# Three changes to the stage between, and V leaving its bank by VectorE

## The diff under test

One more chunk runs in the first stage (13, not 12), two fewer in the last (11, not 13), so the stage between has 40 chunks, not 39. The ring of three bank pairs goes on to the end of that stage (`RING_END`). Column copies are made two chunks ahead, not one. The projection's bias and the high and low part of the first strip of the retention are computed inside the stage between, not behind it. V is taken from its bank by one VectorE addition of its bias into the staging buffer; before, ScalarE copied it and GpSimd added the bias there. The semaphore `qkv_taken` becomes `qk_taken`, and waits on V's bank go to `v_staged`. The SyncE program is the same.

```diff
--- before.py
+++ after.py
...
@@ -59,7 +59,9 @@
     XBUF = 6
     LAG_T, LAG_DOWN = 2, 3
 
-    ROWS_LAG = 4
+    ROWS_LAG = 3
+
+    CHUNKS_AHEAD = 5
     C_SLOTS = STRIPS + LAG_DOWN
 
     CHAIN1, CHAIN2 = 3 + 3 * NEWTON_STEPS, 3 + 3 * NEWTON_STEPS
...
@@ -80,7 +82,7 @@
     def last_slot(i):
 
         needed = next(s for s in range(STRIPS) if last_chunk_of(min(s + 3, STRIPS - 1)) >= i)
-        return max(min(needed, i - last_chunk_of(3) - 1), -1)
+        return max(min(needed, i - CHUNKS_AHEAD), -1)
 
     A_SCORES = {}
     for i in range(CHUNKS):
...
@@ -89,7 +91,7 @@
             A_SCORES[rows_slot(i)] = i
     A_VALUES = {s + 1: i for s, i in A_SCORES.items()}
 
-    RING_FIRST = len(A_SCORES)
+    RING_FIRST, RING_END = len(A_SCORES), LAST_PASS + CHUNKS_AHEAD
     C_SCORES = {}
     for i in range(CHUNKS):
         if last_slot(i) >= 0:
...
@@ -97,12 +99,16 @@
             C_SCORES[last_slot(i)] = LAST_PASS + i
     C_VALUES = {s + 1: i for s, i in C_SCORES.items()}
     BEFORE_C = [LAST_PASS + i for i in range(CHUNKS) if last_slot(i) < 0]
+    assert len(BEFORE_C) == CHUNKS_AHEAD
     C_VALUES[0] = BEFORE_C[-1]
     BETWEEN = list(range(RING_FIRST, LAST_PASS)) + BEFORE_C
 
     ON_ACT, ON_POOL = "scalar", "gpsimd"
     COPIES = {i: (ON_ACT if i % 3 == 2 else ON_POOL, ON_ACT) if i < 2 * CHUNKS else
               (ON_POOL, ON_ACT if i % 2 else ON_POOL) for i in range(FIRST_COL, LAST_PASS)}
+
+    FIRST_STRIP_AT = LAST_PASS + last_chunk_of(0) + 2
+    assert FIRST_STRIP_AT in BEFORE_C
 
     PENDING = [RING_FIRST - 1] if STRIPS in A_VALUES else []
     assert max(C_VALUES) < STRIPS
...
@@ -236,15 +242,18 @@
 
         def pair_slot(i, j):
 
-            return (2 * (i - RING_FIRST) + j) % 3 if RING_FIRST <= i < LAST_PASS else j
+            return (2 * (i - RING_FIRST) + j) % 3 if RING_FIRST <= i < RING_END else j
 
         def slot_users(i):
 
             mine = {pair_slot(i, 0), pair_slot(i, 1)}
             return max((2 * e + j for e in range(i) for j in range(2) if pair_slot(e, j) in mine), default=None)
 
+
+        LAST_OF_SLOT2 = max(2 * i + j for i in range(RING_FIRST, RING_END) for j in range(2) if pair_slot(i, j) == 2)
+
         def o_bank(i):
-            return t_bank if RING_FIRST <= i < LAST_PASS and i % 2 else o_one
+            return t_bank if RING_FIRST <= i < RING_END and i % 2 else o_one
 
         def summed(i):
             return i // CHUNKS % 2 == 1
...
@@ -426,11 +436,6 @@
 
             pool.wait_ge(setup_ready, 1)
 
-            def a_slot(b, s):
-                if in_image(s - 1):
-                    pool.wait_ge(qkv_taken, taken_no(b, s, 0))
-                    add_row(v_stage[:, (s - 1) % 2], v_stage[:, (s - 1) % 2], v_bias).then_inc(v_staged, 1)
-
             def copy_columns(b, i):
                 for j, who in enumerate(COPIES.get(i, ())):
                     if who == ON_POOL:
...
@@ -443,14 +448,20 @@
                     pool.tensor_tensor(lines(ret, i), by_line(o_part[i % 2]), lines(ret, i),
                                        ALU.add).then_inc(o_summed, 1)
 
+            def add_proj_bias(b, u):
+                pool.wait_ge(x2_in[u % XBUF], nth(b, u, XBUF, STRIPS))
+                add_row(x2[:, u % XBUF], x2[:, u % XBUF], proj_bias).then_inc(xb_done, 1)
+
+            def low_of_ret(b, u):
+                pool.wait_ge(ret_hi, strip_no(b, u) + 1)
+                pool.tensor_tensor(ret_t[:, 1], tokens(ret, u), ret_t[:, 0].bitcast(F32),
+                                   ALU.subtract).then_inc(ret_lo, 1)
+
             def c_slot(b, s):
                 u = s + 1
                 if in_image(u):
-                    pool.wait_ge(x2_in[u % XBUF], nth(b, u, XBUF, STRIPS))
-                    add_row(x2[:, u % XBUF], x2[:, u % XBUF], proj_bias).then_inc(xb_done, 1)
-                    pool.wait_ge(ret_hi, strip_no(b, u) + 1)
-                    pool.tensor_tensor(ret_t[:, 1], tokens(ret, u), ret_t[:, 0].bitcast(F32),
-                                       ALU.subtract).then_inc(ret_lo, 1)
+                    add_proj_bias(b, u)
+                    low_of_ret(b, u)
                 u = s - LAG_T
                 if in_image(u):
 
...
@@ -466,17 +477,16 @@
                                            ALU.subtract).then_inc(act_lo[half], 1)
 
             def image(b, more):
-                for s in range(2, STRIPS + 1):
-                    a_slot(b, s)
                 for i in BETWEEN:
-                    copy_columns(b, i + 1)
+                    copy_columns(b, i + 2)
                     if i > RING_FIRST:
                         add_direction(b, i - 1)
-                c_slot(b, -1)
-                last_stage(b, more, a_slot, c_slot)
-
-            for s in range(2):
-                a_slot(0, s)
+                    if i == LAST_PASS:
+                        add_proj_bias(b, 0)
+                    if i == FIRST_STRIP_AT:
+                        low_of_ret(b, 0)
+                last_stage(b, more, lambda b, s: None, c_slot)
+
             run_images(image, B)
 
         @block.tensor
...
@@ -524,9 +534,10 @@
                     pe.wait_ge(probs_done, b * 2 * CHUNKS_IMG + user + 1)
                 if RING_FIRST <= i <= FIRST_COL:
 
-                    pe.wait_ge(qkv_taken, taken_no(b, STRIPS, 0))
+                    pe.wait_ge(qk_taken, taken_no(b, STRIPS, 0))
+                    pe.wait_ge(v_staged, strip_no(b, STRIPS))
                 elif i < RING_FIRST:
-                    pe.wait_ge(qkv_taken, taken_no(b, last_strip_of(i), 1) + 1)
+                    pe.wait_ge(qk_taken, taken_no(b, last_strip_of(i), 1) + 1)
                 q, k = lines(q_img, i), lines(k_img, i)
                 if i in COPIES:
                     for engine in sorted(set(COPIES[i])):
...
@@ -543,7 +554,7 @@
                 pe.wait_ge(v_in[i % VBUF], nth(b, i, VBUF, CHUNKS_IMG))
                 if i:
 
-                    pe.wait_ge(o_taken, chunk_no(b, i) - (1 if RING_FIRST < i <= LAST_PASS else 0))
+                    pe.wait_ge(o_taken, chunk_no(b, i) - (1 if RING_FIRST < i < RING_END else 0))
                 pe.wait_ge(probs_done, (chunk_no(b, i) + 1) * 2)
                 o = o_bank(i)
                 for l in range(LINES):
...
@@ -558,20 +569,23 @@
                 return rot[j % 2] if s == 0 else rot[(3 * s + j + 1) % 2]
 
             def bank_free(b, s, j, first):
+
                 if s == 0 and j < 2:
                     if not first:
                         pe.wait_ge(gelu_done, up_no(b, 0, 0) - 1 + j)
                 elif (s, j) == (0, 2):
-                    pe.wait_ge(qkv_taken, taken_no(b, 0, 0) + 1)
-                elif (s, j) == (1, 0):
-                    pe.wait_ge(qkv_taken, taken_no(b, 0, 2) + 1)
+                    pe.wait_ge(qk_taken, taken_no(b, 0, 0) + 1)
                 elif (s, j) == (1, 1):
                     if first:
-                        pe.wait_ge(qkv_taken, taken_no(b, 0, 1) + 1)
+                        pe.wait_ge(qk_taken, taken_no(b, 0, 1) + 1)
                     else:
                         pe.wait_ge(final_done, strip_no(b, 0))
+                elif (s, j) == (1, 0) or j == 1:
+                    pe.wait_ge(v_staged, strip_no(b, s - 1) + 1)
+                elif j == 0:
+                    pe.wait_ge(qk_taken, taken_no(b, s - 1, 1) + 1)
                 else:
-                    pe.wait_ge(qkv_taken, taken_no(b, s, j) - 1)
+                    pe.wait_ge(qk_taken, taken_no(b, s, 0) + 1)
 
             def a_slot(b, s, first=False):
                 if in_image(s + 1):
...
@@ -604,7 +618,7 @@
             def down(b, u, after_k):
 
                 if after_k:
-                    pe.wait_ge(qkv_taken, taken_no(b + 1, 0, 1) + 1)
+                    pe.wait_ge(qk_taken, taken_no(b + 1, 0, 1) + 1)
                 else:
                     pe.wait_ge(gelu_done, up_no(b, u, 1) + 1)
                 for half in range(2):
...
@@ -622,6 +636,9 @@
             def c_slot(b, s, more):
                 if in_image(s):
                     pe.wait_ge(ret_lo, strip_no(b, s) + 1)
+                    if s == 0:
+
+                        pe.wait_ge(probs_done, b * 2 * CHUNKS_IMG + LAST_OF_SLOT2 + 1)
                     if s >= 3:
                         pe.wait_ge(gelu_done, up_no(b, s - 3, 0) + 1)
                     elif s:
...
@@ -637,7 +654,7 @@
                     if u:
                         pe.wait_ge(lo_done, t_no(b, 1, u - 1) + 1)
                     else:
-                        pe.wait_ge(o_taken, chunk_no(b, LAST_PASS))
+                        pe.wait_ge(o_taken, chunk_no(b, RING_END))
                     transposes(norm2[:, u % 3])
                 if s in C_VALUES:
                     values(b, C_VALUES[s])
...
@@ -663,9 +680,11 @@
             def image(b, more):
                 for s in range(2, STRIPS):
                     a_slot(b, s)
+                for i in PENDING:
+                    values(b, i)
                 for i in BETWEEN:
                     scores(b, i)
```

(34 more changed lines are left out.)

## What the kernel has to compute

```python
# x: (8, 80, 80, 256) float32; 8 heads of 32
h = layer_norm(x, ln1_g, ln1_b)
q, k, v = split(h @ qkv_w + qkv_b, 3, axis=-1)       # each by heads
out_h = einsum('bnhHw,bnHwc->bnhwc', einsum('bnhwc,bnHwc->bnhHw', q, k) * decay_h, v)
out_w = einsum('bnhwW,bnhWc->bnhwc', einsum('bnhwc,bnhWc->bnhwW', q, k) * decay_w, v)
x = x + (((out_h + out_w) * 0.5) @ proj_w + proj_b) * gamma
h = layer_norm(x, ln2_g, ln2_b)
return x + gelu(h @ ffn_w1 + ffn_b1) @ ffn_w2 + ffn_b2
```

## The kernel as it stood

| what | before |
|---|---|
| median of 3 runs (lowest to highest) | 3995.67 us (3971.26 to 4002.13) |
| the profiled execution, its time | 3985.66 us |
| its span | 3983.9 us |
| mean granted TensorE clock | 0.942 |
| TensorE matmul busy | 3680.3 us, 92% |
| VectorE busy | 2461.6 us, 62% |
| ScalarE busy | 2183.8 us, 55% |
| GpSimd busy | 2051.4 us, 51% |

### Its profile

How to read it: one execution, slowest core, us unless ns; L and a number is a source line. 1 busy time by engine, 2 the same in 40 slices (tenths; PEclk the granted TensorE clock), 3 DMA queues, 4 the chain that set the end, 5 groups by cost and what they waited for, 6 DMA issues and landing times.

```text
span 3983.9 us, 143605 instructions
## 1 busy us (share of the span) xinstructions
PE 3680.3 (92%) x61812; PEld 3457.4 (87%) x61812; DVE 2461.6 (62%) x7599; ACT 2183.8 (55%) x4346; POOL 2051.4 (51%) x1742
## 2 busy tenths in 40 slices
PE   6989999799997999989999899997999979999899
PEld 6878988699886999869988799886999869998799
DVE  4566655676556765567655676557665566655665
ACT  4545665456654566545665356654566545665355
POOL 1247832578225772257722577225772357723577
PEclk9989999899998999879998799998999889998799
DMA  3332223222233222322232222332223222232221
GB/s 98 100 89 68 79 79 98 84 70 77 83 94 91 68 72 91 90 85 71 72 94 88 81 71 71 94 91 79 77 74 96 88 80 74 70 103 84 76 74 57
DMA packets 436599, 326.89 MB, mean 82 GB/s; under 512 B 24576, under 2 KB 435456, under 8 KB 435968
## 3 DMA queue, kind: packets, MB, share of 16 engines
q1 hardware_dynamic: 435968, 317.70, 26.5%
HBM read 212.75 MB, written 104.86 MB: 80 GB/s over the span
## 4 chain that ended last, share of the span: by engine, by line
PE 82%; DVE 8%; ACT 3%; issue 3%; POOL 3%; DMA 1%; SPq 0%; ACTq 0%; DVEq 0%; POOLq 0%
PE ps L515 41%; PE ps L615 15%; PE ps L538 13%; PE ps L551 9%; DVE probs L880 5%; PE ps L507 4%; POOL img L443 1%; DMA v_chunk<-v_rows 1%; ACT img L769 1%; POOL cols L438 1%; POOL act_t L465 1%; DVE h_t L869 0%; ACT act_t L773 0%; ACT img L715 0%; DVE bn L803 0%
## 5 line engine op out<-in xcount | busy, mean ns | idle before, releaser
L880 DVE TENSOR_TENSOR probs<-ps,decay 80x800 f32<-80x800 f32 x1024 | 966.8, 977 | 363.2 <-PE ps L538 362.4
L425 POOL TENSOR_TENSOR shared<-shared,v_bias 128x512 f32<-128x512 f32 x200 | 258.2, 1291 | 1009.6 <-ACT shared L726 1009.6
L465 POOL TENSOR_TENSOR act_t<-img,act_t 128x512 fp32r<-128x512 f32 x400 | 517.1, 1293 | 408.6 <-ACT act_t L773 389.6
L769 ACT ACTIVATE img<-ps,up_bias 128x256 f32<-128x256 f32 x800 | 332.2, 466 | 663.7 <-PE ps L515 663.7
L615 PE MATMUL ps<-w_down,act_t 128*128 128x256 f32 x4800 | 624.3, 286 | 30.2 <-POOL act_t L465 21.3
L515 PE MATMUL ps<-h_t,w_qkv 128*128 128x256 f32 x4800 | 648.7, 288 | 3.6 <-ACT img L715 2.5
L869 DVE TENSOR_TENSOR h_t<-ps,h_t 128x512 fp32r<-128x512 f32 x400 | 276.2, 690 | 563.8 <-ACT h_t L680 563.2
L615 PEld LDWEIGHTS ps<-w_down,act_t 128*128 128x128 f32 x4800 | 586.0, 191 | 44.0 <-ACT img L769 24.8
L515 PEld LDWEIGHTS ps<-h_t,w_qkv 128*128 128x128 f32 x4800 | 594.2, 191 | 24.5 <-issue 13.8
L515 PE MATMUL ps<-h_t,w_up 128*128 128x256 f32 x4800 | 613.6, 284 | 1.4 <-DVE h_t L869 1.2
L551 PE MATMUL ps<-probs,v_chunk 80*32 80x80 f32 x20480 | 553.0, 260 | 48.4 <-issue 19.8
(11 more groups left out here) (70 smaller groups left out, 4883.2 us busy)
## 6 DMA issues: line engine op xcount, KB each, us to landing
v_chunk<-v_rows SPq DMA_DIRECT2D x512, 200.0 KB, 2.9
img<-in_x SPq DMA_DIRECT2D x232, 256.0 KB, 2.8
v_rows<-shared SPq DMA_DIRECT2D x200, 256.0 KB, 2.3
out<-img SPq DMA_DIRECT2D x200, 256.0 KB, 2.1
shared<-in_x SPq DMA_DIRECT2D x168, 256.0 KB, 3.0
img<-in_L_conv_ffn_w SPq DMA_DIRECT2D x2, 512.0 KB, 7.8
img<-in_L_conv_qkv_w SPq DMA_DIRECT2D x1, 768.0 KB, 6.0
img<-in_L_conv_proj_w SPq DMA_DIRECT2D x1, 256.0 KB, 6.7
```

The source lines that it names most:

```text
L425: return pool.tensor_tensor(dst, src, row[:, :].unsqueeze(1).broadcast_to([P, T, C]), ALU.add)
L465: pool.tensor_tensor(act_t[:, 1, ks], act_f[:, ks], act_t[:, 0, ks].bitcast(F32), ALU.subtract).then_inc(act_lo[half], 1)
L769: last = act.activation(act_f[:, k], rot[half][:, i * STRIP:(i + 1) * STRIP], ACT.Gelu, bias=up_bias[:, k:k + 1])
L880: dve.tensor_tensor(probs[:, i % 2, heads].rearrange("p e (l n) -> p e l n", l=LINES), pairs[pair_slot(i, j)][:, :, 0:CH].rearrange("p e ( ...
```

## Timing with the edit

Change in run time: -2.8%.

| what | before | after |
|---|---|---|
| median of 4 runs each (lowest to highest) | 3993.84 us (3971.26 to 4002.13) | 3874.52 us (3869.22 to 3887.51) |
| ratio, 95% interval | | 0.9715 (0.9668 to 0.9762) |
| the profiled execution: time, span | 3985.66 us, 3983.9 us | 3877.11 us, 3875.3 us |
| mean granted TensorE clock | 0.942 | 0.966 |

Timed again beside the experiments, the kernel before took 3986.59 us (median of 13 runs) and 3986.44 us (8 runs); against these the gain is 112 us. The page after: busy time by engine, and the granted clock in 40 slices.

A forecast was written before the change was run, and what follows sets the result against it. TensorE was taken to bound the kernel, with idle time at both ends of the stage between. Gains of 2.6, 4.2 and 1.8 us less a 0.9 loss made 7.7 us an image, 62 over eight: 3934 us, between 3902 and 3966.

The forecast's parts named there:

- The moved chunks and the longer ring of banks: Stage between: one chunk moved ahead saves 2.35 us, costs 0.96; two from the last stage lose 0.9; third bank pair gains 1.8.
- The waits at the seams: Entry into the stage between: gain 2.6 us an image; exit to the first projection: gain 4.2 us.
- the wait before the first projection: Exit of the stage between: 4.17 us wait for the retention's low part, all taken as gained by making it two chunks earlier.
- V's earlier exit: Entry into the stage between: one VectorE addition of about 0.69 us replaces two steps, so the fetch comes some 1.2 us sooner.
- a chunk moved into the first stage: Fills the gap at the entry: saves 2.35 us in the stage between, costs about 0.96 us of scores in the first stage.
- the third pair of banks: Last three chunks of the stage between: every 2.35 us instead of 2.96, a gain of 1.8 us an image.
- a chunk in the last stage: Costs two times about 0.96 us of full TensorE; two moved into the stage between at 2.35 lose 0.9 us an image.
- The column copies: Column chunks of the stage between: the forecast had no term for copying two chunks ahead, so zero gain.
- Its strongest way to a slower kernel: VectorE-bound stretches lower TensorE's clock; all 40 chunks at about 3.1 us lose 16 us an image, near 4060 us; slower: 0.03.

## Review

### Why the prediction was wrong

The main cause of what the forecast lacked is TensorE's granted clock. The forecast counted waits and moved chunks in the stage between (the 40 chunks of an image that run between its first and its last stage), 62 us in all, and these went nearly as it said. On top of them, with the same matmuls, the time at the lower of the clock's two levels (1.2 GHz, a granted clock of 0.5) fell from 464.6 to 262.9 us in the two traces. What that is worth can be estimated from runs of one and the same program: over 13 runs of the kernel before, 0.01 less of mean granted clock, which is some 80 us more at the lower level, went with some 17 us more of time (3970.93 us at 0.951, 4004.92 us at 0.934). Taken as the price of the clock, that is about 0.21 us for each microsecond at the lower level, and so some 43 us of the 119.

Three parts were undone alone in the changed kernel (3874.52 us). With the first projection's input made behind the stage between again it took 3922.7 us, 48 more; with the column copies one chunk ahead 3917.3 us, 43 more; with V on ScalarE and GpSimd 3894.81 us, 20 more. They come to 111 us, of the 119 (or of 112, against the 3986.59 us that the kernel before took when it was timed beside these runs). The differences are read between medians of runs that spread by 0.2 to 0.8%, so V's share above all is rough. The moved chunks and the longer ring of banks, forecast at some 18 us together, weren't undone alone, so the parts needn't simply add.

**The waits at the seams: right.** The forecast took 4.2 us an image off the wait before the first projection, at the exit of the stage between (the second seam); it is gone, and with that projection's input made late again it is back at 4.17 us. It took 3.6 us off the entry into that stage (the first seam), by V's earlier exit and by a chunk moved into the first stage, and the trace has 4.3; the 1.0 us that the moved chunk was to cost the first stage came to 0.1. Of the 3.6 us, V's earlier exit was taken as 1.2, 10 us in all; undone alone it cost 20, of which the trace shows 1.5 us an image at this seam and 0.7 us in the first three strips of the last stage. It took 1.8 us off the last chunks of the stage by the third pair of banks; the trace has 1.9. It priced a chunk in the last stage at 1.9 us; two fewer gave 3.8.

**The column copies: the step that failed.** The forecast gave no gain to copying two chunks ahead; its term was zero, without a reason given, and TensorE's waits for those copies are indeed small, some 10 us in the whole kernel before. With the copies alone put back to one chunk ahead, the changed kernel took 43 us more; with them alone moved to two ahead, the kernel before took 3954.86 us, 32 less. With one chunk ahead, the copy for chunk n stands in its engine's program behind the store (and on GpSimd the addition) of chunk n-3, though its buffer is free once the scores of chunk n-2 are done; with two ahead it stands in front of them. The late copies make small waits, and with them the clock spends 40.1 us an image of chunks 16 to 40 at its lower level, against 18.9 us. A chunk takes 3.17 us there, against 2.44 at the upper level.

That the clock passes most of this cost on is borne out by a sum. Over the whole trace the late copies put 450.2 us at the lower level, not 262.9; at the 0.21 us from above that is an estimated 39 us, and the waits for the copies are 8.5 us: together 48 of the 52 us between the two traces. Late copies with two useless matmuls added to each column chunk point the same way: the time at the lower level in chunks 16 to 40 fell to 2.0 us an image, and the kernel, with more to do, took 3904.16 us, 13 less than without them, which is within the noise of these runs. Why the lower level lasts so long once entered was not settled. In chunks 16 to 40 of the changed kernel TensorE's matmuls filled 98% of the time at the lower level and 79% at the upper.

**The clock stood only on the slower side of the forecast.** Its strongest way to a slower kernel was that all chunks run at the lower level; that the clock could rise wasn't priced. So the gain at the second seam was sized too small: without the wait, the first three strips of the last stage took 18.55 us an image, not 20.46. Filling the idle stretches of the kernel before with useless matmuls, with no wait taken away, gave the same 18.55 us there, and 17 us in all (3969.91 us). With the input made late again, those strips took 19.9 us, and 5.7 us of that at the lower level, not 1.7. So making the first projection's input early is worth 48 us, not the 34 us of its wait.

**A theory that fell.** After the result, the shorter seam seemed to explain the column chunks: the clock had fallen at the first seam in eight images of eight, and after the change in three. With useless matmuls in the seams of the kernel before, the clock stayed up over the first one in all eight images, and chunks 16 to 40 still took 66.5 us (67.1 before).

**The Trainium skill beside these rows.** "TensorE: Matmul & The Clock Gate", section "Part 1: The HAM clock gate", says that "the default state is throttled, and activity releases the throttle", with levels of 1.2 and 2.4 GHz. The traces agree: only the levels 0.5 and 1.0 occur, the same 40 score matmuls take 0.96 us at one and 1.57 at the other, and useless matmuls alone raised the mean clock from 0.943 to 0.989 in the kernel with late copies. In the Trainium skill, "VectorE: DVE Perf Modes", section "The TRN2 errata", gives an fp32 addition of two tensors as (N + 151) / 0.96 ns, without naming a bank of TensorE's results as an operand. Worked out for 512 elements that is an estimate of 691 ns; V's addition, which reads such a bank, took 690 ns here.

### What to carry to other kernels

In a stage where TensorE shares the pace with another engine, price a wait twice: by its own length, and by what the granted clock does after it. Compare the share of time at each clock level, and the time of one unit of work at each level, before you call a small wait harmless; here copies made one chunk later brought TensorE 8.5 us of waits and the kernel 43 us. Runs of one program that were granted different clocks give that second price from the record: here about 0.21 us for each microsecond at the lower level. Work that only fills TensorE's idle time can tell a cost of the clock from a cost of the delay where the idle time is long, as at the seams; inside the column chunks the added work took back nearly all that the clock gave, and the answer was within the noise.

### What the runs showed of the hardware

- The clock fell behind short waits as well: in the column chunks (16 to 47) of the changed kernel it fell 12 times in the trace, and the waits just ahead were between 0.2 and 2.2 us each.
- A stretch at the lower level that began there lasted from 3.4 to 27.3 us, and up to 44.4 us with the copies one chunk ahead.
- Runs of the same program differ with the clock they are granted: 13 runs of the kernel before lie between 3970.93 us at 0.951 and 4004.92 us at 0.934.
- Useless matmuls can pay for themselves: 20 of them at the first seam and 18 at the second of every image (112 columns, about 0.25 us each) made the kernel before 17 us faster (3986.59 to 3969.91 us).
